# Routing of a mixture of experts, moved from a block of its own into the loop of the attention before it

## The diff under test

The block of routing behind the attention is removed, and its steps go into the attention's iterations, for two sequences (a pair) at a time. VectorE takes the statistics of each finished sequence, GpSimd the power, ScalarE writes the normalised row twice (for the transpose and into the record), TensorE transposes it; per pair TensorE multiplies with the gate weights and counts ranks, both in columns of bank 7, and VectorE picks the expert. An expert takes pages of 128 rows as it fills them: GpSimd keeps the counts and page numbers in 25 small steps per pair and at once scatters the pair's two blocks of 128 records with two indirect DMAs. For the pairs inside the hardware loop (1 to 10) the records are first copied by a DMA of SyncE into a staging tile; that copy of pair n-6 is issued after the context loads of pair n, and GpSimd waits for it before the scatters. Records get one more word, the expert, and the experts of the blocks are read back from the first row of each page. The loop runs five iterations beyond the last sequence instead of two.

```diff
-    for it in range(-ahead, 4):
+def staged_quads(eng, n, body, ahead, behind):
+    first, last = -(-behind // 4), (n - ahead) // 4
+    for it in range(-ahead, 4 * first):
         body(it, it // 4, it % 4)
-    with eng.Fori(1, turns) as turn:
+    with eng.Fori(first, last) as turn:
         for k in range(4):
             body(turn * 4 + k, turn, k)
-    for it in range(4 * turns, n + 2):
+    for it in range(4 * last, n + behind):
...
@@ SyncE
-            with sp.Fori(1, B // 2) as pair:
-                load_ctx(pair * 2, 0)
-                load_ctx(pair * 2 + 1, 1)
+            def stage_rows(pair, pp):
+                sp.wait_ge(ro["gate"], pair * 4 + 4)
+                sp.dma_start(stage[:, pp, :, :], rec[:, bass.ds(pair * 2, 2), :]).then_inc(staged_in[pp], 16)
+            AHEAD = 6
+            for n in range(1, STAGED[0] + AHEAD):
+                load_ctx(n * 2, 0)
+                load_ctx(n * 2 + 1, 1)
+            loads = B // 2 - STAGED[0] - AHEAD
+            with sp.Fori(0, loads // 2) as turn:
+                for k in range(2):
+                    n = turn * 2 + (STAGED[0] + AHEAD + k)
+                    load_ctx(n * 2, 0)
+                    load_ctx(n * 2 + 1, 1)
+                    stage_rows(turn * 2 + (STAGED[0] + k), (STAGED[0] + k) % 2)
+            for n in range(B // 2 - loads % 2, STAGED[1] + AHEAD):
+                if n < B // 2:
+                    load_ctx(n * 2, 0)
+                    load_ctx(n * 2 + 1, 1)
+                stage_rows(n - AHEAD, (n - AHEAD) % 2)
...
+            for n in range(4):
+                sp.wait_ge(placed[n // 2][n % 2], 16 * (B // 4))
+            with nc.allow_non_contiguous_dma(reason="the expert of each block, from its first row"):
+                sp.dma_start(block_e[:], sorted_blocks[:, 0, EXPERT:REC].rearrange("j c -> c j").bitcast(I32)).then_inc(blocks_in, 16)
...
@@ GpSimd
+            def route_scale(k, par):
+                pool.wait_ge(ro["stats"], 2 * k + 2)
+                at_least(pool, ro["xn"], 2 * k - 2)
+                r, m, v = r_rstd[:, par:par + 1], r_shift[:, par:par + 1], r_mv[:, par, :]
+                pool.tensor_tensor(r, v[:, 1:2], powers[:, 2:3], ALU.add).then_inc(ro["rstd"], 1)
+                pool.tensor_tensor(m, zero[:], v[:, 0:1], ALU.subtract).then_inc(ro["rstd"], 1)
+                pool.wait_ge(ro["rstd"], 4 * k + 1)
+                pool.tensor_tensor(r, r, powers[:, 1:2], ALU.pow).then_inc(ro["rstd"], 1)
+                pool.wait_ge(ro["rstd"], 4 * k + 3)
+                pool.tensor_tensor(m, m, r, ALU.mult).then_inc(ro["rstd"], 1)
+            def route_pages(pair, use, pp):
+                k = pair * 2
+                def after(n):
+                    at_least(pool, ro["page"], pair * 25 + n)
+                mine, here, there = onehot[:, pp, :, :], seen[:, pp, :], seen[:, 1 - pp, :]
+                ahead = ranks[:]
+                full, over = g_full[:, 0, :], g_over[:, 0, :]
+                s0, s1, s2 = (t[:, 4:4 + E] for t in g_scan)
+                for n in range(2):
+                    at_least(pool, placed[1 - pp][n], use * 16 + pp * 16)
+                pool.wait_ge(ro["ranks"], pair * 3 + 3)
...
+                pool.tensor_tensor(s0, g_over[:, 0, :], g_over[:, 1, :], ALU.add).then_inc(ro["page"], 1)
...
+                pool.tensor_tensor(g_one[:].unsqueeze(2), g_two[:, :, 0:1], g_two[:, :, 1:2], ALU.add).then_inc(ro["page"], 1)
+                after(15)
+                pool.tensor_tensor(g_hold[:, 0:1], powers[:, 0:1], powers[:, 0:1], ALU.add).then_inc(ro["page"], 1)
+                pool.tensor_copy(place[:, pp, :], g_one[:]).then_inc(ro["page"], 1)
...
+                after(17)
+                if isinstance(pair, int):
+                    pool.wait_ge(ro["gate"], 2 * k + 4)
+                else:
+                    pool.wait_ge(staged_in[pp], use * 16 + pp * 16)
+                pool.tensor_tensor(g_hold[:, 1:2], powers[:, 0:1], powers[:, 0:1], ALU.add).then_inc(ro["page"], 1)
+                for n in range(2):
+                    row = rec[:, k + n, :] if isinstance(pair, int) else stage[:, pp, n, :]
+                    pool.indirect_dma_start(out=sorted_rows,
+                                            out_offset=bass.IndirectOffsetOnAxis(ap=place[:, pp, n:n + 1], axis=0),
+                                            in_=row, in_offset=None, bounds_check=BLOCKS * 128 - 1, oob_is_err=False
+                                            ).then_inc(placed[pp][n], 16)
             def attn1(it, turn, slot):
-                if live(it, B):
-                    for j in range(NB):
-                        scale_probs(it, slot % 2, j, c)
-                if isinstance(it, int) and it == PART_STEP + 1:
-                    powers_of_var(ro, 0, False)
-            staged_quads(pool, B, attn1, ahead=4)
-            powers_of_var(ro, 1, False)
-            pool.wait_ge(ro["place"], 1)
-            pool.wait_ge(ro["rec"], B + 1)
+                par, old, pair = slot % 2, it - 2, turn * 2 + slot // 2 - 3
+                if live(it, B):
+                    scale_probs(it, par, 0, c)
+                    scale_probs(it, par, 1, c)
+                if live(old, B):
+                    route_scale(old, par)
+                if live(it, B):
+                    scale_probs(it, par, 2, c)
+                    scale_probs(it, par, 3, c)
+                if par == 0 and live(pair, B // 2):
+                    route_pages(pair, turn - 2 + slot // 2, 1 - slot // 2)
+            pool.wait_ge(ro["tables"], 18)
             pool.wait_ge(blanked, 16)
-            for b in range(B):
-                pool.indirect_dma_start(out=sorted_rows, out_offset=bass.IndirectOffsetOnAxis(ap=place[:, b:b + 1], axis=0),
-                                        in_=rec[:, b, :], in_offset=None, bounds_check=BLOCKS * 128 - 1, oob_is_err=False
-                                        ).then_inc(ro["placed"], 16)
+            staged_quads(pool, B, attn1, ahead=4, behind=5)
...
@@ TensorE
+                if par == 1 and live(pick, B // 2):
+                    pe.wait_ge(ro["xT"], pick * 2 + 2)
+                    at_least(pe, c["x"], capped(old, B))
+                    for n in range(2):
+                        mm = pe.matmul(bank[7][:, 128 + n * E:128 + n * E + E], r_rowT[:, n, :], w_gate_t[:],
+                                       start=(n == 0), stop=(n == 1), skip_group_check=True)
+                    mm.then_inc(ro["l_pe"], 1)
+                if par == 0 and live(rank, B // 2):
+                    pe.wait_ge(ro["pick"], rank * 5 + 5)
+                    at_least(pe, ro["seen"], rank * 2)
+                    pe.wait_ge(ro["xT"], capped(it - 3, B))
+                    at_least(pe, c["x"], capped(old, B))
+                    mine, were, b_ = onehot[:, 1 - here, :, :], seen[:, 1 - here, :], bank[7]
+                    pe.matmul(b_[:, 128:128 + 2 * E].rearrange("p (n e) -> p n e", n=2), before_bf[:], mine,
+                              start=True, stop=False, skip_group_check=True)
+                    pe.matmul(b_[:, 128:128 + 3 * E].rearrange("p (n e) -> p n e", n=3), ones_bf[:],
+                              were.unsqueeze(1).to_broadcast([L, 3, E]), start=False, stop=False, skip_group_check=True)
+                    pe.matmul(b_[:, 128 + E:128 + 3 * E].rearrange("p (n e) -> p n e", n=2), ones_bf[:],
+                              mine[:, 0:1, :].to_broadcast([L, 2, E]), start=False, stop=False, skip_group_check=True)
+                    pe.matmul(b_[:, 128 + 2 * E:128 + 3 * E], ones_bf[:], mine[:, 1, :],
+                              start=False, stop=True, skip_group_check=True).then_inc(ro["ranks_pe"], 1)
...
+                    if par == 1 and live(pick, B // 2):
+                        pe.wait_ge(ro["lg"], pick + 1)
+                    if par == 0 and live(rank, B // 2):
+                        pe.wait_ge(ro["ranks"], rank * 3 + 3)
                     project(1, bank[7], 0, L, S, c["k_pe"])
...
+                if live(norm, B):
+                    pe.wait_ge(ro["xn"], 2 * norm + 1)
+                    if live(first, B):
+                        pe.wait_ge(c["k"], 2 * it + 5)
+                    else:
+                        pe.wait_ge(c["x"], capped(old + 1, B))
+                        if par == 1:
+                            at_least(pe, ro["lg"], pick + 1)
+                        else:
+                            at_least(pe, ro["ranks"], rank * 3 + 3)
+                    pe.transpose(bank[7][:, L + S:2 * L + S], r_xn[:, npar, :], ident[:]
+                                 ).then_inc(ro["xT_pe"], 1)
...
-            staged_quads(pe, B, attn1, ahead=4)
-            pe.wait_ge(late_in, 16 * 6)
...
-            pe.wait_ge(ro["v"], 7)
-            for e in range(E):
-                mm = pe.matmul(bank[4][0:B, e:e + 1], onehot_bf[:, e, :], ones_bf[:, 0:1], start=(e == 0), stop=(e == E - 1),
-                               skip_group_check=True)
```

(236 more changed lines are left out.)

101 lines of the change are left out of this document (31 added, 70 removed).

## The program it belongs to

```python
x = x + tanh(g_xattn[1]) * xattn1(layernorm(x), ctx, ctx)   # 16 heads of 64, 120 context rows
x = x + tanh(g_ffn[1]) * moe(layernorm(x))

def moe(x):                                  # x as 4096 rows of 128
    logits = x @ w_gate + b_gate             # 8 experts
    probs = softmax(logits)
    route_p, route_idx = max(probs), argmax(probs)
    h = relu(x @ W1[e] + b1[e])              # 512 wide
    y = h @ W2[e] + b2[e]
    return y[route_idx] * route_p            # the one expert that was picked
```

## Where the time went without the edit

| what | value |
|---|---|
| time, median of 3 runs | 1036.69 us (1032.86 to 1038.27) |
| the profiled execution: its own time, its span | 1036.23 us, 1034.5 us |
| TensorE busy, share of the span | 851.7 us, 82% |
| VectorE, ScalarE, GpSimd busy | 719.7 us, 523.0 us, 437.5 us |
| of the 80 us from 640 to 720: TensorE, VectorE, ScalarE, GpSimd busy | 80.00, 64.09, 52.37, 26.38 us |
| a load of 240 KB, from issue to landing | 2.8 us |

### Profiler output for the unedited kernel

The page is one execution under the profiler, slowest core; times in us unless marked ns, Lnnn a source line. Parts: engine busy times, 40 slices in busy tenths (PEclk is TensorE's granted clock), DMA queues, the critical chain, the costliest instruction groups (busy, mean ns, idle before and its releaser), DMA issues. The chain is left out here.

```text
span 1034.5 us, 27527 instructions
## 1 busy us (share of the span) xinstructions
PE 851.7 (82%) x8550; PEld 677.9 (66%) x8551; DVE 719.7 (70%) x1700; ACT 523.0 (51%) x1088; POOL 437.5 (42%) x560
## 2 busy tenths in 40 slices
PE   0648888888887799699999999999999971079995
PEld 0425555555555477489999999999998871046663
DVE  3648999999997577488878778888887743034442
ACT  1325666666665455276666666666666520023331
POOL 2436666666677222333333333333333413724443
PEclk9869999999999799799999999999999965579998
DMA  5675555555554200000000000000000011222221
GB/s 167 199 164 127 136 136 136 136 136 136 136 139 146 66 0 0 6 11 6 7 7 5 5 5 7 5 5 5 5 2 1 16 68 46 102 65 70 68 67 28
DMA packets 111130, 66.44 MB, mean 64 GB/s; under 512 B 77401, under 2 KB 106844, under 8 KB 110960
## 3 DMA queue, kind: packets, MB, share of 16 engines
q1 hardware_dynamic: 107584, 59.55, 22.6%
q0 software_dynamic: 2784, 6.33, 1.7%
q10 hardware_dynamic: 720, 0.00, 0.0%
HBM read 54.38 MB, written 11.93 MB: 64 GB/s over the span
## 5 line engine op out<-in xcount | busy, mean ns | idle before, releaser
L515 POOL TENSOR_TENSOR b_t<-b_t,rden 128x480 f32<-128x480 f32 x128 | 125.1, 987 | 271.4 <-DVE rden L1194 271.4
L487 POOL TENSOR_TENSOR b_t<-b_t,mx 128x480 f32<-128x480 f32 x128 | 126.1, 986 | 89.5 <-DVE mx L1225 89.1
L964 ACT ACTIVATE b_t<-b_t 128x480 f32<-128x480 f32 x128 | 77.6, 606 | 81.0 <-POOL b_t L487 80.8
L1029 ACT COPY prT<-bank 120x512 f32<-120x512 f32 x128 | 69.0, 590 | 93.9 <-PE bank L762 93.9
L1349 DVE TENSOR_TENSOR b_t<-bank,mx 128x480 f32<-128x480 f32 x128 | 84.2, 658 | 12.8
L1222 DVE TENSOR_TENSOR b_t<-bank,w_t 128x480 f32<-128x480 f32 x128 | 83.5, 653 | 13.6 <-PE bank L618 13.3
L958 ACT COPY prT<-bank 120x512 f32<-120x512 f32 x128 | 71.2, 582 | 32.1 <-PE bank L629 32.0
L1225 DVE TENSOR_REDUCE mx<-b_t 128x4 f32<-128x480 f32 x128 | 83.6, 653 | 4.4
L1346 DVE TENSOR_REDUCE mx<-bank 128x4 f32<-128x480 f32 x128 | 83.1, 649 | 2.7 <-PE bank L743 2.7
L1189 DVE TENSOR_REDUCE den<-b_t 128x4 f32<-128x480 f32 x128 | 82.3, 643 | 2.6 <-ACT b_t L1035 0.5
L1477 DVE TENSOR_TENSOR work<-bank,b_t 128x512 f32<-128x512 f32 x39 | 27.0, 692 | 81.7 <-PE bank L902 81.7
(11 more groups left out here) (211 smaller groups left out, 2044.8 us busy)
## 6 DMA issues: line engine op xcount, KB each, us to landing
w_t<-in_fside_Bx16xSxS SPq DMA_DIRECT2D x128, 240.0 KB, 2.8
sorted_rows<-blank SPq DMA_DIRECT2D x1, 5031.0 KB, 21.9
ctx_tok<-in_ctx SPq DMA_DIRECT2D x64, 60.0 KB, 1.9
work<-sorted_rows SPq DMA_DIRECT2D x39, 65.0 KB, 1.8
work<-sorted_rows SPq DMA_DIRECT2D x39, 64.0 KB, 1.9
rec<-in_x SPq DMA_DIRECT2D x32, 64.0 KB, 2.3
w_t<-in_L_ffn_W SPq DMA_DIRECT2D x1, 2048.0 KB, 8.9
b_t<-in_L_ffn_b SPq DMA_DIRECT2D x1, 2048.0 KB, 7.0
```

Source lines behind the costliest of these rows:

```text
L487: pool.tensor_tensor(s, s, mx[:, par, HB * j:HB * j + HB].unsqueeze(2).to_broadcast([L, HB, S]), ALU.subtract).then_inc(a["shifted"], 1)
L515: pool.tensor_tensor(p, p, rden[:, par, HB * j:HB * j + HB].unsqueeze(2).to_broadcast([L, HB, S]), ALU.mult).then_inc(s["normed"], 1)
L964: act.activation(p, p, ACT.Exp).then_inc(a["exp"], 1)
```

## Expected

TensorE was taken to set the pace in the second attention's loop, with a serial routing chain behind it; 1036.7 less 50 saved plus 80 in the loop gave 1066, taken as 1063 us for overlapping waits, range 1035 to 1086.

## Timing with the edit

Run time went up by 3.9%.

The change makes the kernel slower: 1075.53 us (median of 4 runs, 1072.43 to 1078.24) against 1035.18; the ratio is 1.0387, with a 95% interval of 1.0345 to 1.0429. The profiled spans are 1076.3 and 1034.5 us, 41.8 apart.

What follows compares the result with a forecast made beforehand.

Steps and rivals of the forecast that it cites:

- mechanism: Attention loop: GpSimd waits in order for a late staging copy before scattering and scaling, so TensorE gets its scaled block late.
- The unrolled end of the loop: Not priced separately; the twelve sequences outside the ten delayed pairs were together to cost 10 us.
- The size of one hold: Attention loop: scaled block some 6.9 us in, wanted at 1.97; 4.9 us lost, 5.4 with the second block.
- How many: Attention loop: ten pairs run with the late staging copy, 10 x (5.4 + 1.6) = 70 us.
- What the loop pays without holds: Attention loop, per sequence: about 0.4 us of added TensorE products plus about 0.4 waiting on bank 7.
- The tail: Behind the attention: routing chain takes 26 us from 834.67 instead of 76.25, so 50 us are saved.
- The sum: Whole kernel: 1036.7 - 50 + 80 = 1066 us, taken as 1063 because some waits overlap.
- The alternative on the other side: Staging copy ready before GpSimd asks; loop pays only 32 x 0.8 = 26 us, time 1012; faster had chance 0.14.

## Review

### Why the prediction was right, and where its sum was off

The forecast was 1063 us, slower, with 1035 to 1086 as the range; 1075.5 was measured. Its direction and its mechanism held; its sum lacked TensorE's lower clock behind each hold and the unrolled end of the loop.

- **Main cause.** The change is slower because nine of the sixteen pairs hold TensorE: GpSimd waits in order for a staging copy that SyncE issues behind a context load, an iteration after the records are ready; the scaling of the next sequence stands behind that wait. TensorE waited 51.4 us for scaled blocks, 48.7 of them in these nine holds. With the copy issued one load earlier for eight of the nine, the kernel took 1024.1 us, and the ninth, still late, held its iteration for 20.4 us, where the same iteration of a pair with an early copy took 13.6. With the copy left late but the wait and the scatters moved behind the next scalings, it took 1018.1 us. So the hold costs 57.4 us (1075.5 less 1018.1), 6.4 a pair, and the run with eight early copies gives the same price (51.4 less, 6.4 a pair). Without it the move of the routing gains about 20 us: 1018.1 against 1038.2 for the kernel before, measured again beside that run.
- **The size of one hold.** The forecast had the first scaled block ready 6.9 us after the scores begin, from a copy of 3.2, two scatters at 1.27 and a scaling of 0.99 (these add to 6.7), and so TensorE 4.9 us late, with 0.5 more for the second block. The copy did land 3.2 us in (661.88 to 665.12), but from there to the issue of the second scatter it took 3.1 us instead of 2.5; TensorE stood still for 5.13 to 5.50 us, 5.4 on average. The second block cost no wait. What the sum put at nothing is TensorE's clock: in all nine holds it fell to 0.50 while TensorE stood still, and came back only 3.0 to 6.2 us after TensorE had gone on (table in the last section). The nine held iterations keep TensorE busy for 131.8 us, where the same iteration with an early copy keeps it busy for 12.64: 18.0 us more in all, 2.0 a hold. An early copy leaves a wait of 0.9 us for bank 7 in that iteration, which the held one does not have, and 5.4 + 2.0 - 0.9 is 6.5, close to the 6.4 that the runs give. So about a third of the price of a hold is the lower clock behind it.
- **How many.** Ten were forecast, nine came. The tenth copy (pair 10) has no context load ahead of it any more, and its iteration, 857.25 to 869.65, took 12.40 us: a pair without a late copy, and without a hold, in the kernel after itself.
- **What the loop pays without holds.** 0.8 us per sequence was forecast. With the wait moved behind the scalings, four iterations in turn take 12.67, 12.68, 12.62 and 13.71 us; from the scores of sequence 12 to those of sequence 24 it is 12.92 us per sequence, against 12.17 before. With the early copy 12.6 and 13.5 alternate, 13.07 on average. In the long iterations TensorE's key projection waits about 1 us until VectorE has read the ranks out of bank 7. So the term is 0.75 to 0.9 and was right.
- **The unrolled end of the loop, the step that was missed.** It was taken to cost no more than the ordinary 0.8 per sequence, but between the scores of sequence 27 and the last residual sum the change needs 73.8 us instead of 65.8, and 5.3 of these 7.9 lie behind the last sequence's scores (893.16 to 918.39 against 811.76 to 831.65). Of these 5.3, 2.4 are idle time of TensorE and 3.0 longer busy time, with a mean granted clock of 0.93 instead of 1.00. There the page steps of pair 12 stand ahead of the last sequence's scaling:

Timeline of the kernel after, near the end of the loop:

```profile
893.76 1.93 POOL L563 TENSOR_TENSOR b_t<-b_t,rden 128x480 f32<-128x480 f32 x2
...
901.98 0.20 POOL L666 TENSOR_TENSOR g_hold<-powers 128x1 f32<-128x1 f32 x1
...
905.07 1.94 POOL L563 TENSOR_TENSOR b_t<-b_t,rden 128x480 f32<-128x480 f32 x2
906.12 0.65 PE L896 MATMUL bank<-ident,b_t 128*120 128x128 f32 x4 [2.46 <-POOL b_t L563]
```

  GpSimd goes from its last scaling of one sequence (to 895.69) through steps and scatters to the first of the next at 905.07, 9.4 us. In the loop that hides behind TensorE's work of 12 us; at the end there is less of it, and TensorE waits 2.7 us without any staging copy. This is read from the trace; no run changed it.
- **The tail.** 50 us were to be saved behind the attention; it is 46.2 (from the last residual sum to the first expert transpose 79.3 before, 33.1 after). What is left is mostly GpSimd: the steps of the last two pairs start 7.3 and 18.6 us after the last residual sum, and each pair takes 9.4 us of it even when it waits for no scatter (measured with the wait for the last pair's scatters made weaker, where the tail shrank from 33.1 to 30.3).
- **The sum.** Forecast: +80 in the loop, -50 behind it. Measured: +86.7 and -46.2, and 1.2 in the experts. That the loop came so near is in part luck: one hold fewer than forecast and a dearer one, with the clock's share unforeseen, nearly cancel (nine at 6.5 are 58.5 us, ten at 5.4 were 54). The alternative on the other side, 1012 us if the copy came in time, is close to the 1018.1 of the run without the hold.

The Trainium skill, "DMA: Bandwidth & Descriptors", section "Anatomy of one DMA — SWDGE (gpsimd) path", says that a DMA issued by GpSimd has a fixed cost of about 2.0 us, most of it completion, beside its bytes; by its fit a scatter of 132,608 bytes (128 records of 259 words) is an estimate of 2.3 us. The trace differs a little: the scatters land in 2.4 to 3.1 us, 2.7 in the median, and that decides.

### What to carry to other kernels

When work goes into an engine's idle time inside a loop, look at what it waits for and at what stands behind that wait in the same engine's order: GpSimd was busy only a third of the time, and a copy per pair queued behind an unrelated load cost 57 us, where the move of the routing gains about 20 without it. Count with a stall what comes after it, too: here 2.0 of 6.5 us per hold were products at half the clock. Trace each new wait back through the queue that serves it, to the iteration in which its request is really issued; a request behind a prefetch takes over that prefetch's wait. And price the unrolled ends of a pipelined loop by themselves, since the engine that hid the added work runs out of its own work there first.

### What the runs showed of the hardware

TensorE's granted clock fell in every hold, but holds of nearly the same length cost different amounts. Stretches of the kernel after, one iteration each (stretch, length, then busy us and instructions of PE, PEld, DVE, ACT, POOL, then PE's granted clock as a share of full speed, DMA share, GB/s):

```profile
616.17:628.80 12.63, 12.63 (x135) 11.72 (x134) 10.84 (x29) 8.99 (x20) 6.45 (x28) 1.00 0.02 5
628.80:649.26 20.46, 15.01 (x135) 13.70 (x134) 10.99 (x33) 9.19 (x21) 10.59 (x18) 0.83 0.08 29
...
661.88:681.20 19.32, 13.92 (x135) 12.62 (x134) 11.08 (x33) 9.09 (x21) 10.41 (x18) 0.91 0.09 31
```

Both held iterations have TensorE idle for about 5.4 us, and in both it goes on at a granted clock of 0.50, the lower of its levels of 1.2 and 2.4 GHz. In the first the clock is still low in the output product of 16 matmuls, which takes 2.97 us, in the second it is back at 1.00 by then, and the product takes 1.95 as in unheld iterations: 20.46 against 19.32 us. The nine holds, with the clock read in steps of 0.1 us:

| scores begin | TensorE busy, us | TensorE idle, us | clock falls, us after it went idle | clock back at 1.00, us after it went on | output product, us |
|---|---|---|---|---|---|
| 563.27 | 15.31 | 5.50 | 4.7 | 6.0 | 3.27 |
| 596.70 | 14.05 | 5.42 | 2.0 | 3.3 | 2.01 |
| 628.80 | 15.01 | 5.45 | 4.0 | 5.3 | 2.97 |
| 661.88 | 13.92 | 5.40 | 5.0 | 3.1 | 1.95 |
| 693.82 | 14.95 | 5.41 | 3.8 | 5.2 | 2.90 |
| 726.80 | 13.90 | 5.39 | 5.0 | 3.0 | 1.95 |
| 758.72 | 14.92 | 5.45 | 3.8 | 5.1 | 2.86 |
| 791.71 | 15.44 | 5.45 | 4.9 | 6.2 | 3.41 |
| 825.22 | 14.28 | 5.13 | 2.0 | 3.8 | 2.23 |

In the run with the wait and the scatters moved behind the next scalings the clock is 1.00 from 520 to 680 us. Busy time therefore counts the clock as well as the work: with the same 8603 matmul instructions TensorE is busy for 866.9 us in the kernel after and for 848.4 with eight early copies.

A step on GpSimd of 128 x 8 elements takes 0.20 us, and steps that wait for one another follow every 0.27 to 0.30 us, from 128 x 2 (0.19 us each) to 128 x 16 (0.22): from the first step of a pair to the last before the scatters it is 6.5 us (925.73 to 932.25).
